# A decoder layer: key projections of the first group placed between the self-attention's steps, x2 carried by the first result row, four output buffers in the last stage

### What does this kernel compute?

```python
x = _layernorm(x + _L0_attn_ref(x, L0_attn_Wq, L0_attn_Wk, L0_attn_Wv), axis=-1)
x = _layernorm(x + _L0_xattn_ref(x, ctx_768, mask_BxS2_bf1, ...), axis=-1)
x = _layernorm(x + _L0_ffn_ref(x, L0_ffn_Wg, L0_ffn_W1, L0_ffn_W2), axis=-1)

# inside _L0_ffn_ref: N = 8192 tokens, E = 8, K = 2, cap = N * K * 1.25 / E = 2560
logits = x @ Wg.T
top_v, top_i = jax.lax.top_k(logits, K)
gates = jax.nn.softmax(top_v, axis=-1)
...
keep = pos_f < cap
exp_batches = jnp.zeros((E, cap, d), x.dtype).at[flat_e, pos_safe].set(x[tok], mode='drop')
inp, gate = jnp.split(jnp.einsum('ecd,edf->ecf', exp_batches, W1), 2, axis=-1)
h = jax.nn.gelu(inp, approximate=False) * gate
exp_out = jnp.einsum('eci,eid->ecd', h, W2)
contrib = jnp.where(keep, gates_f, 0.0)[:, None] * exp_out[flat_e, jnp.minimum(pos_safe, cap - 1)]
out = jax.ops.segment_sum(contrib, tok, num_segments=N)
```

### What does the change do?

- Prologue: the key slots 0 to 2 are issued after the self-attention's scores, slot 3 after its transposes, 4 to 7 before x1 is turned; query slots 8 to 11 follow x1, and 12 to 15 are issued in the first pass of the main loop, between its two halves of scores. A separate map of banks (first_bank) serves them. The mask of the self-attention waits for causal_set and no longer for all constants.
- Result rows: row (t, b, j) instead of (b, t, j), so that a token t of four consecutive sequences has 4 KB in one piece. x2 is stored to the rows j = 0, zeros are preset to the rows j = 1 only. A routed row gets one more column (D + 2), 1 for the first choice and 0 for the second; in the expert stage VectorE adds this factor times the routed token to each result row. GpSimd waits for x2_saved before it scatters.
- Last stage: no load of x2, one add instead of two, four output buffers instead of two, and the negative product of mean and reciprocal deviation in one operation of VectorE (minus_mean) instead of two of GpSimd.

```diff
@@ -56,7 +56,7 @@
 BANK = 512
-DW = D + 2
+DW = D + 3
 FILL_ROWS = 1024
@@ -108,7 +108,7 @@
         ys_d = nc.dram_tensor("result_rows", [TOKENS * K2, D], F32, kind="Internal").ap()
-        x2_d = nc.dram_tensor("tokens_x2", [TOKENS, D], F32, kind="Internal").ap()
+        ys_by_token = ys_d.rearrange("(t b j) d -> t b j d", t=T, j=K2)
@@ -232,17 +232,16 @@
                        xgT_done xg_hi_kept xg_lo_kept inp_done gates_done gelu_done hid_done y_done y_kept yg_out0 yg_out1
-                       x2_back0 x2_back1 x2_back2 x2_back3 y_back0 y_back1 y_back2 y_back3 r3_summed r3_var r3_rstd out_ready out_saved0 out_saved1""".split():
+                       y_back0 y_back1 y_back2 y_back3 r3_summed r3_var r3_rstd nb_set out_ready out_saved0 out_saved1 out_saved2 out_saved3""".split():
             s[name] = sem(name)
         flat_P = [P[i][:].rearrange("p h j -> p (h j)") for i in range(2)]
-        x2b = [flat_P[i // 2][:, (i % 2) * GB * D:(i % 2 + 1) * GB * D].rearrange("p (b d) -> p b d", b=GB) for i in range(TRING)]
-        final = [flat_P[i][:, 2 * GB * D:3 * GB * D].rearrange("p (b d) -> p b d", b=GB) for i in range(2)]
+        final = [flat_P[i // 2][:, (i % 2) * GB * D:(i % 2 + 1) * GB * D].rearrange("p (b d) -> p b d", b=GB) for i in range(TRING)]
         yb = [flat_q[:, i * 2 * GB * D:(i + 1) * 2 * GB * D].rearrange("p (b j d) -> p b j d", j=2, b=GB) for i in range(TRING)]
...
         rs3, nb3 = [sb(f"rs3_{i}", [T, GB]) for i in range(TRING)], [sb(f"nb3_{i}", [T, GB]) for i in range(TRING)]
-        lne3 = lnt[:, 0, :]
+        lne3 = [lnt[:, i, :] for i in range(2)]
@@ -269,6 +268,11 @@
             pair = ps_t if slot % 4 < 2 else ps_w
+            return pair[:, slot % 2, :]
...
+        def first_bank(slot):
...
+            pair = (ps_t, ps_v, ps_t, ps_v, ps_t, ps_v, ps_w, ps_t)[slot // 2]
             return pair[:, slot % 2, :]
@@ -326,9 +330,8 @@
-                rows = TOKENS * K2
-                for z in range(half * rows // 2, (half + 1) * rows // 2, FILL_ROWS):
-                    sp.dma_start(ys_d[z:z + FILL_ROWS].rearrange("(p r) d -> p (r d)", p=128), zeros[:]).then_inc(s["ys_filled"], 16)
+                for z in range(half * B // 2, (half + 1) * B // 2, FILL_ROWS // 128):
+                    sp.dma_start(ys_by_token[:, z:z + FILL_ROWS // 128, 1, :], zeros[:]).then_inc(s["ys_filled"], 16)
@@ -362,9 +365,8 @@
                     sp.wait_ge(s["x2_done"], g)
-                    at_row = (g - 1) * (GB * T)
-                    rows2 = x2_d[at_row:at_row + GB * T] if isinstance(g, int) else x2_d[bass.ds(at_row, GB * T)]
-                    sp.dma_start(rows2.rearrange("(b t) d -> t b d", t=T), x2[:]).then_inc(s["x2_saved"], 16)
+                    of = slice((g - 1) * GB, g * GB) if isinstance(g, int) else bass.ds((g - 1) * GB, GB)
+                    sp.dma_start(ys_by_token[:, of, 0, :], x2[:]).then_inc(s["x2_saved"], 16)
                 if ahead:
@@ -402,12 +404,8 @@
-            sp.wait_ge(s["x2_saved"], 16 * NG)
...
             def results_of(t):
-                rows = K2 * GB * T
-                part = ys_d[t * rows:(t + 1) * rows] if isinstance(t, int) else ys_d[bass.ds(t * rows, rows)]
-                return part.rearrange("(b t j) d -> t b j d", t=T, j=K2)
+                return ys_by_token[:, t * GB:(t + 1) * GB] if isinstance(t, int) else ys_by_token[:, bass.ds(t * GB, GB)]
@@ -415,28 +413,22 @@
-            def load_x2(t, u):
-                sp.dma_start(x2b[u], tokens_of(x2_d, t)).then_inc(s[f"x2_back{u}"], 16)
...
-            def store(t, par):
+            def store(t, u):
                 sp.wait_ge(s["out_ready"], t + 1)
-                sp.dma_start(tokens_of(out_rows, t), final[par]).then_inc(s[f"out_saved{par}"], 16)
+                sp.dma_start(tokens_of(out_rows, t), final[u]).then_inc(s[f"out_saved{u}"], 16)
...
                         sp.wait_ge(s["r3_summed"], t + 1)
-                        load_x2(t + TRING, u)
                         load_y(t + TRING, u)
                     if not (isinstance(t, int) and t == 0):
-                        store(t - 1, (u + 1) % 2)
...
-            for u in range(TRING):
-                load_x2(u, u)
+                        store(t - 1, (u - 1) % TRING)
@@ -445,9 +437,9 @@
             token_groups(NG // TRING - 1, more=False)
-            store(NG - 1, 1)
-            for u in range(2):
-                sp.wait_ge(s[f"out_saved{u}"], 16 * NG // 2)
+            store(NG - 1, TRING - 1)
+            for u in range(TRING):
+                sp.wait_ge(s[f"out_saved{u}"], 16 * NG // TRING)
@@ -474,8 +466,8 @@
             chain.link(pool.memset(causal[:], 0.0))
-            chain.link(pool.affine_select(out=causal[:], in_=causal[:], pattern=[[-1, T]], compare_op=ALU.is_ge,
-                                          fill=MASKED, base=0, channel_multiplier=1))
+            pool.affine_select(out=causal[:], in_=causal[:], pattern=[[-1, T]], compare_op=ALU.is_ge,
+                               fill=MASKED, base=0, channel_multiplier=1).then_inc(s["causal_set"], 1)
             chain.link(pool.memset(neg_half[:], -0.5))
@@ -494,6 +486,8 @@
                 chain.link(pool.memset(rev[:, e:e + 1], float(X - e)))
+            for j in range(2):
+                chain.link(pool.memset(routed[:, j, :, D + 2], float(1 - j)))
             pool.memset(top[:], 0.0).then_inc(s["consts"], 1)
@@ -592,7 +586,8 @@
-            pool.wait_ge(s["ys_filled"], 16 * TOKENS * K2 // FILL_ROWS)
+            pool.wait_ge(s["ys_filled"], 16 * TOKENS // FILL_ROWS)
+            pool.wait_ge(s["x2_saved"], 16 * NG)
@@ -616,14 +611,11 @@
                         pool.wait_ge(s["out_ready"], t - (TRING - 1))
-                    chain.link(rsqrt(rs3[u][:], mv3[u][:, :, 1], lne3))
-                    chain.link(pool.tensor_tensor(nb3[u][:], mv3[u][:, :, 0], rs3[u][:], ALU.mult))
-                    alone(pool)
-                    pool.tensor_scalar(nb3[u][:], nb3[u][:], -1.0, None, ALU.mult).then_inc(s["r3_rstd"], 1)
+                    rsqrt(rs3[u][:], mv3[u][:, :, 1], lne3[u % 2]).then_inc(s["r3_rstd"], 1)
...
             with pool.Fori(1, NG // TRING) as i:
-                chain.enter(i, 1, 3 * TRING)
+                chain.enter(i, 1, TRING)
                 token_groups(i)
@@ -654,7 +646,7 @@
-            def keep_kq(g, parts):
+            def keep_kq(g, parts, bank=bank):
@@ -670,9 +662,11 @@
             self_exp(0)
+            keep_kq(0, range(0, 3), first_bank)
             self_PT(0)
+            keep_kq(0, range(3, HP), first_bank)
             turn_x1(0)
-            keep_kq(0, range(H))
+            keep_kq(0, range(HP, HP + HB), first_bank)
@@ -702,15 +696,21 @@
                         act.wait_ge(s["act_chain"], g + 1)
+                        if isinstance(g, int) and g == 0:
+                            keep_kq(0, range(HP + HB, H), first_bank)
                     if k == 3 and routes(g):
...
                     if c:
+                        ahead = isinstance(g, int) and g == 0 and k == 0
+                        if ahead:
+                            exp_half(cnt, k, 0)
                         act.wait_ge(s["v_done"], GB * g + (k + 1))
                         copy(V[k % 2][:S2], ps_v[:S2].rearrange("p b (h e) -> p (b h) e", e=E)).then_inc(s["v_kept"], 1)
-                        exp_half(cnt, k, 0)
+                        if not ahead:
+                            exp_half(cnt, k, 0)
                     if p:
@@ -778,12 +778,12 @@
                 for u in range(TRING):
-                    t, par = TRING * i + u, u % 2
-                    act.wait_ge(s["r3_rstd"], t + 1)
-                    if not isinstance(t, int) or t >= 2:
-                        act.wait_ge(s[f"out_saved{par}"], (t - 2) * 8 + (16 - 8 * par))
+                    t = TRING * i + u
+                    act.wait_ge(s["nb_set"], t + 1)
+                    if not isinstance(t, int) or t >= TRING:
+                        act.wait_ge(s[f"out_saved{u}"], i * 16)
                     for b in range(GB):
-                        last = nc.scalar.activation(final[par][:, b, :], r3[u][:, b, :], ACT.Identity,
+                        last = nc.scalar.activation(final[u][:, b, :], r3[u][:, b, :], ACT.Identity,
                                                     scale=rs3[u][:, b:b + 1], bias=nb3[u][:, b:b + 1])
@@ -862,10 +862,11 @@
+            dve.wait_ge(s["consts"], 1)
             dve.wait_ge(s["token_no"], 1)
...
                 for j in range(2):
-                    last = v.tensor_scalar(result_row[:, j, b:b + 1], ps_s[:, 0, 0:1], float(K2), float(K2 * T * b + j),
+                    last = v.tensor_scalar(result_row[:, j, b:b + 1], ps_s[:, 0, 0:1], float(K2 * B), float(K2 * b + j),
                                            ALU.mult, ALU.add)
@@ -930,7 +931,7 @@
                 dve.wait_ge(s["slots_done"], g)
-                chain.link(v.tensor_scalar(result_row[:], result_row[:], float(K2 * GB * T), None, ALU.add))
```

(54 more changed lines are left out.)

### Where does the old version spend its time?

How to read it: one execution, slowest core, us unless ns; L and a number is a source line. 1 busy time by engine, 2 the same in 40 slices (tenths; PEclk the granted TensorE clock), 3 DMA queues, 4 the chain that set the end, 5 groups by cost and what they waited for, 6 DMA issues and landing times. The chain is left out here.

```text
span 1284.2 us, 28353 instructions
## 1 busy us (share of the span) xinstructions
PE 1144.5 (89%) x9795; PEld 975.7 (76%) x9795; DVE 910.9 (71%) x2016; ACT 711.7 (55%) x1124; POOL 747.7 (58%) x846
## 2 busy tenths in 40 slices
PE   5899999999999999999999999999982699999800
PEld 4788888888888888888888888888771588888700
DVE  3567787878788787878787787878773355554456
ACT  3666666666666666666666666666651233333225
POOL 4244464747464555647464665647555277777767
PEclk7999999999999999999999999999986799999955
DMA  7552310101010010101010100100001233233378
GB/s 228 224 186 76 146 39 11 43 16 35 14 32 25 22 33 14 38 13 42 13 35 16 30 27 20 37 12 18 9 22 36 63 95 100 82 101 87 108 234 259
DMA packets 70763, 84.78 MB, mean 66 GB/s; under 512 B 8922, under 2 KB 52963, under 8 KB 70720
## 3 DMA queue, kind: packets, MB, share of 16 engines
q1 hardware_dynamic: 61504, 67.28, 16.5%
q0 software_dynamic: 9216, 16.94, 4.1%
HBM read 39.84 MB, written 46.43 MB: 67 GB/s over the span
## 5 line engine op out<-in xcount | busy, mean ns | idle before, releaser
L532 POOL TENSOR_TENSOR P<-P,rec 128x968 f32<-128x968 f32 x128 | 231.1, 1805 | 179.4 <-DVE rec L889 178.2
L877 DVE TENSOR_REDUCE top<-ps_scores 128x8 f32<-128x968 f32 x128 | 147.8, 1155 | 83.1 <-PE ps_scores L1168 79.6
L603 POOL DMA_INDIRECT result_rows<-kT,qT x160 | 157.2, 983 | 71.3 <-issue 69.1
L680 ACT ACTIVATE P<-shifted,rn 128x968 f32<-128x968 f32 x128 | 140.8, 1100 | 89.5 <-DVE shifted L880 89.4
L538 POOL DMA_INDIRECT routed_rows<-routed,slot x128 | 132.2, 1032 | 96.6 <-DVE slot L931 57.8
L887 DVE TENSOR_REDUCE total<-P 128x8 f32<-128x968 f32 x128 | 148.0, 1156 | 29.1 <-ACT P L680 25.7
L880 DVE TENSOR_TENSOR shifted<-ps_scores,top 128x968 f32<-128x968 f32 x128 | 149.3, 1166 | 5.5
L1182 PE MATMUL ps_values<-PT,V 121*64 121x128 f32 x2048 | 144.3, 281 | 4.2 <-ACT PT L634 3.9
L1082 PE MATMUL ps_turned<-ident,P 128*121 128x128 f32 x1024 | 143.8, 283 | 2.9 <-POOL P L532 2.7
L634 ACT ACTIVATE PT<-ps_turned 121x1024 f32<-121x1024 f32 x128 | 130.3, 1018 | 19.6 <-PE ps_turned L1082 16.2
L1082 PEld LDWEIGHTS ps_turned<-ident,P 128*121 128x121 f32 x1024 | 121.6, 183 | 24.0 <-issue 18.5
(11 more groups left out here) (194 smaller groups left out, 2359.5 us busy)
## 6 DMA issues: line engine op xcount, KB each, us to landing
routed_rows<-unused SPq DMA_DIRECT2D x20, 520.0 KB, 6.1
qT<-routed_rows SPq DMA_DIRECT2D x40, 260.0 KB, 2.7
result_rows<-zeros SPq DMA_DIRECT2D x16, 512.0 KB, 5.9
qT<-result_rows SPq DMA_DIRECT2D x16, 512.0 KB, 5.1
xT<-in_xT_dram SPq DMA_DIRECT2D x16, 256.0 KB, 2.6
x_raw<-in_x_dram SPq DMA_DIRECT2D x16, 256.0 KB, 2.8
tokens_x<-x SPq DMA_DIRECT2D x16, 256.0 KB, 2.3
P<-tokens_x SPq DMA_DIRECT2D x16, 256.0 KB, 4.2
```

Of the source, the lines that this page charges most:

```text
L532: pool.tensor_tensor(part, part, rec[half][:].unsqueeze(2).broadcast_to([T, HH, KEYS]), ALU.mult).then_inc(s["probs_normed"], 1)
L603: pool.indirect_dma_start(out=ys_d, out_offset=bass.IndirectOffsetOnAxis(ap=xg[u % RING][:, r, D:D + 1].bitcast(I32), axis=0), in_=yg[u % ...
L680: nc.scalar.activation(P[k % 2][:, HH * half:HH * (half + 1), :].rearrange("p h j -> p (h j)"), shifted[half][:].rearrange("p b h j -> p ( ...
L877: chain.link(v.tensor_reduce(top[:], scores, AX_X, ALU.max))
```

### How long did it take before?

| | |
|---|---|
| median of 3 runs | 1286.39 us (1285.12 to 1288.4) |
| profiled execution, its time | 1285.93 us |
| its span | 1284.2 us |
| PE busy | 1144.5 us (89%) |
| DVE busy | 910.9 us (71%) |
| ACT busy | 711.7 us (55%) |
| POOL busy | 747.7 us (58%) |
| granted TensorE clock, mean | 0.949 |

### What was expected?

The prediction gave three stretches their own limits: path to first scores -6.5 us, GpSimd's scatters in the experts +1.2, full DMA engines in the tail -8. The sum, -13.3 us, gave 1273 us, 8 times in 10 between 1265 and 1281.

### What happened to the run time?

Run time went down by 1.6%.

1266.70 us median (1265.32 to 1269.21), against 1287.39 us (1285.12 to 1289.82) for the kernel before in the same session: ratio 0.9841, 95% interval 0.9816 to 0.9866, 20.7 us less. In another session the same kernel took 1266.32 us, ratio 0.9845 (0.9830 to 0.9860). The profiled span went from 1284.2 to 1264.9 us.

What follows compares the result with a forecast made beforehand.

Steps and rivals of the forecast that it cites:

- Prologue, forecast -6.5 us: Start of the kernel up to VectorE's first scores: keys in TensorE's gaps and scores after four query slots, counted as -6.5 us.
- The early keys: Prologue: key slots put into TensorE's gaps between the self-attention's steps take up to 6.8 us off the path to first scores.
- The deferral: Prologue: scores begin after four query slots, about 3 us less; the deferred slots still run before the second half of scores.
- A delay of the self-attention: Prologue: the earlier slots delay the self-attention by 1 to 2 us, which returns part of the gain.
- Experts, forecast +1.2 us: Expert stage: GpSimd's back-to-back scatters set its end and their number stays; only the first scatter starts later, +1.2 us.
- That the multiply-adds fit: Expert stage: four more VectorE multiply-adds per tile, 1.13 us, fit into its 2.06 us of idle time per tile.
- Last stage, forecast -8 us: Tail: twelve x2 loads, one VectorE add and two GpSimd operations per group go, four output buffers end ScalarE's wait: -8 us.
- the next limit: Tail: VectorE, at over 2 us a group, becomes the limit after the DMA engines, so not all is gained.
- Its reading of the bytes: Tail: DMA engines are full at 334 GB/s; 3.1 MB of x2 loads disappear, 9.4 us at that rate.

### Why was the prediction right, and which term was too small?

The forecast was 1273 us, 1265 to 1281; measured were 1266.7 us, faster as forecast and near the lower end. The main cause is the last stage: from the last result scatter to the end it shrank from 58.6 to 46.5 us, 12.1 of the 19.3 us of span that went. VectorE's instructions for a group of 512 tokens, which left it no idle time, went from 2.76 to 2.09 us, and the transfers shrank along with them. The prologue gave 8.1 us at the second scores, the experts returned 2.4 us, and 1.5 us went in between without a forecast. The total change was half as large again as the 13.3 us forecast; the range was wide enough to hold it.

- Prologue, forecast -6.5 us: up to 6.8 us for the key slots and about 3 us for the deferred query slots should leave the path to the first scores, and 1 to 2 us come back because the early slots hold up the self-attention. The sum was near, its parts were not. The early keys brought 4.2 us: with the old prologue put back alone the second scores came at 46.6 us and the kernel took 1276.2 us, with the keys early but all queries ahead of the scores at 42.4 us and 1272.8 us. What the forecast lacked is that the keys, where they stood, had run at TensorE's lower clock and the queries behind them at the upper one (granted clock 1.00, 0.40 us a matmul). Without them the queries began at 0.50 and 0.63 us a matmul, and 2.8 us came back. The deferral brought 3.2 to 3.6 us at the second scores. A delay of the self-attention isn't seen: from ScalarE's first copy of the key weights to the transposes of x1 it is 15.54 us before and 15.53 us after. About 0.6 us of the 8.1 us may be chance: that copy, which waits for a load, began at 9.46 us before and 8.88 us after, and in ten traces with the prologue of the kernel after it begins anywhere from 7.9 to 10.1 us.
- Experts, forecast +1.2 us, for a first scatter that starts later behind four more multiply-adds, which else fit into VectorE's idle time: the first scatter followed the first gating product by 1.3 us more, as forecast. That the multiply-adds fit was right too: with four per tile VectorE still idled 0.84 us ahead of a gating product; with eight it didn't any more, and first to last scatter went from 207.3 to 211.8 us. Missing in the forecast: the scatters themselves take longer beside them. Their mean is 976 ns with the multiply-adds left out, 988 with four and 996 with eight, and those over 1.05 us are 2, 14 and 15 of 160; the kernel before, without them as well, has 983 ns and 4. Whether that is the further 1.1 us between first and last scatter (206.3 us before, 207.3 after) isn't resolved: traces with four multiply-adds per tile have 206.7 to 209.4 us there, and the one without 205.2 us.
- The Trainium skill, GPSIMD Engine Reference, section Key points, says that GpSimd shares its SBUF interfaces with VectorE and that VectorE instructions with two SBUF inputs contend with it. These multiply-adds have two. The 2 against 14 long scatters agree with it; that eight give only 15 doesn't show a cost in proportion.
- Last stage, forecast -8 us: this is the term that was too small, by 4 us. It took the full DMA engines as the limit, 9.4 us for the bytes of x2, and then "VectorE, at over 2 us a group, becomes the next limit, so not all is gained". VectorE was no new limit: its own 2.76 us already were the period before, and 2.09 us are the period after. Over the stage the mean went from 2.82 to 2.13 us, which makes 10.2 us over the 15 periods. Another 2.0 us came at the last group, where one add and two operations of GpSimd no longer stand between the last rows and the end, and ScalarE no longer waits for a store (0.69 us before).
- Its reading of the bytes was half of the account: with 256 KB of loads per group put back alone, VectorE works off the four groups that are loaded ahead and then waits for rows at a period of 2.78 us; the stretch is 5.8 us longer, as only nine of the 15 periods are so long. With VectorE's second add put back alone it is 9.7 us longer, with GpSimd's two operations 5.2 us, with two output buffers 5.3 us. These don't add up (26 us against 12.1 us gained), nor is the largest alone the cause: with everything but the add put back the stretch is 57.2 us, 1.3 us short of before. The stage before had two limits at nearly the same period, VectorE's chain (2.76 us) and the transfers (2.78 us), and only a change that shortens both gains 12 us. This one did: after it VectorE's chain takes 2.09 us, and the bytes of a group, at the 375 GB/s measured, an estimated 2.10 us. How GpSimd's operations and the two buffers lengthen the transfers' period further, to 2.99 us with all three put back, stays open.
- The 4 KB pieces and the new order of rows aren't a cause that could be shown: with the old order the last stage took 46.6 us and the scatters 207.4 us.
- Between the second scores and the first gating product the trace has 1.5 us less, 961.5 instead of 963.0 us, which wasn't forecast. Ten traces with the prologue of the kernel after have 961.4 to 962.0 us there, one with the old prologue put back 962.0 us and the one with all queries ahead of the scores 963.0 us. What it comes from stays open.

### What carries over to other kernels?

Where several engines are 80 to 100% busy, write down the period of each one's own chain of instructions, of the transfers and of the buffers' round trip. The gain per period is the difference between the largest before and the largest after, and taking away only one of two equal periods gains little: of the 12.1 us here, 1.3 us with VectorE's add gone alone and 2.4 us with everything gone but the add. Look at single periods and not only at their mean, as loads that run ahead hide a limit for the first groups. To place work early, look for stretches in which an engine waits for others and check that the work's inputs are there by then: eight key slots that needed nothing of the self-attention cost nothing that shows between its steps. Then ask what now stands first where the moved work stood: here the queries took over the stretch at TensorE's lower clock, and 2.8 us came back.

### What was not expected of the hardware?

A GpSimd operation on 128x4 elements is not small: its four per group took 2.5 us back to back, 1.04 us of that for the power alone. VectorE needed less, 2.1 us, for an add and the statistics of 128x512.

TensorE's clock was no fixed quantity in the prologue, not even for one program. In the kernel after, behind a stretch in which TensorE did little but four transposes (24 to 26.4 us), the query slots began at a granted clock of 0.54, near the lower of its levels, 1.2 GHz, with 0.63 us a matmul, and from 30 to 34 us it was 0.99. In ten traces with the same prologue the clock of these 4 us was anywhere from 0.66 to 1.00, and the first scores came between 32.6 and 34.7 us. Versions whose prologues differ by less than 2 us can't be told apart by one trace each.

The last stage with the loads put back moved 375 GB/s for ten us. The Trainium skill, DMA: Bandwidth & Descriptors, section Where 436 GB/s comes from, gives about 358 GB/s, half of what an HBM stack gives to its two cores, as what binds transfers between HBM and SBUF. The measurement, on one core and with reads and writes together, lies above it.
